# Two-layer graph network on one core: where the weights are prepared during the first pairs, and one aggregation moved

## What was changed

- TensorE: `aggregate_u_high` of a pair's first graph moves from the end of an iteration to behind `xw_high_passes` of the next one. 14 products of ones by ones (128x128, float32) are issued before anything else, and 16 more behind the first `make_G`. `make_v` moves from the iteration of pair 2 to the end of that of pair 0, `spread_max(0)` behind it, and `spread_max(1)` to the first half of pair 2.
- ScalarE: the bounds of W1 go behind `xw_high(1)`, those of W2 behind `x1_high(0)`; the high parts of W1 move from pair 0 to pair 2, and those of W2 stand earlier in pair 2.
- VectorE: W0's low parts go behind `scale_incidence(0)`; W1's scale goes to the end of pair 0 and its low parts to pair 2; those of W2 go ahead of the statistics of pair 2. In every iteration, `stats_h` of a first graph now stands ahead of `residual1`.
- GpSimd: `beta_rows` is filled at once; the block T4N is written into `beta_rows` (not `T_diff`), once v is made.

The diff, cut:

```diff
@@ buffers
-                    T3: T_diff[:, :, :], T2: S..., T4N: T_diff[:, :, :]}
+                    T3: T_diff[:, :, :], T2: S..., T4N: beta_rows (as [P, 2, D])}
@@ gpsimd
             pool.dma_start(scales...)
+            pool.wait_ge(scales_loaded, 16)
+            for k in range(KH):
+                nc.gpsimd.tensor_scalar_mul(beta_rows[:, k, :], ones[:, :], scales[:, 1, k:k + 1]).then_inc(
+                    beta_spread, 1)
...
             pool.wait_ge(T_made, 3)
-            pool.wait_ge(w_lo_done, W1_AT + 4)
+            pool.wait_ge(v_ready, 1)
             nc.gpsimd.tensor_tensor(w1_block[T4N], w1_block[B21], w1_block[T2], ALU.subtract).then_inc(T_made, 1)
-            pool.wait_ge(scales_loaded, 16)
-            for k in range(KH):
-                nc.gpsimd.tensor_scalar_mul(beta_rows[:, k, :], ones[:, :], scales[:, 1, k:k + 1]).then_inc(
-                    beta_spread, 1)
@@ tensor
+            def warm_up(count):
+                for _ in range(count):
+                    nc.tensor.matmul(hx_ps[:, 0:P], ones[:, :], ones[:, :], start=True, stop=True)
+
+            pe.wait_ge(consts, 5)
+            warm_up(14)
             pe.wait_ge(ident_made, 1)
             def iteration(i, e):
                     xw_high_passes(i)
                 if within(i - 6, GRAPHS):
+                    aggregate_u_high(i - 6, 2 * ((e + 1) % 4))
                     aggregate_u_low(i - 6, 2 * ((e + 1) % 4))
...
                     xw_low_passes(i)
+                if is_first(i - 2):
+                    spread_max(1)
                 if within(i - 4, GRAPHS):
                     product_4(i - 4)
                 if within(i, GRAPHS):
                     l0_low_passes(i)
-                if is_first(i - 2):
-                    make_v()
...
                     xw_low_passes(i + 1)
-                if is_first(i - 2):
-                    spread_max(1)
...
                     l0_low_passes(i + 1)
-                if is_first(i):
-                    spread_max(0)
...
                     make_G(i + 2, 0)
+                if is_first(i + 2):
+                    warm_up(16)
+                if is_first(i):
+                    make_v()
+                    spread_max(0)
...
                     product_7(i - 2)
-                if within(i - 4, GRAPHS):
-                    aggregate_u_high(i - 4, 2 * ((e + 2) % 4))
@@ scalar
                     x1_high(i - 1, 1)
+                if is_first(i - 2):
+                    w1_weights_high(0, 4)
...
                     adjT_high(i)
-                if is_first(i):
-                    w1_bound(0)
-                    w1_bound(1)
...
                     xT_high(i + 1, 2 * (e % 2) + 1)
-                if is_first(i):
-                    w1_bound(2)
-                    w1_bound(3)
-                if is_first(i - 2):
-                    w2_bound()
...
                     G_high(i + 1, 2 * e + 1)
+                if is_first(i - 2):
+                    w1_weights_high(4, 7)
...
                     gxA_high(i - 2)
+                if is_first(i - 2):
+                    w2_weights_high()
+                if within(i - 2, GRAPHS):
                     gxB2_high(i - 2)
...
                     sums_high(i - 2)
-                if is_first(i - 2):
-                    w2_weights_high()
...
                     xw_high(i + 1)
                 if is_first(i):
-                    w1_weights_high(0, 4)
+                    w1_bound(0) ... w1_bound(3)
...
                     x1_high(i, 0)
                 if is_first(i):
-                    w1_weights_high(4, 7)
+                    w2_bound()
@@ vector
                     sum_u3(i - 4)
+                    stats_h(i - 4, 0, 0)
+                    stats_h(i - 4, 0, 1)
                 if within(i - 6, GRAPHS):
                     residual1(i - 6, 0, 2 * ((e + 1) % 2), 2 * ((e + 1) % 4))
-                if within(i - 4, GRAPHS):
-                    stats_h(i - 4, 0, 0)
-                    stats_h(i - 4, 0, 1)
...
                     x1_low(i - 1, 1)
+                if is_first(i - 2):
+                    weight_scale(1)
+                    w2_columns()
+                    weights_low(W1_AT, W1_AT + 4)
...
                     xT_low(i + 1, 2 * (e % 2) + 1)
                 if is_first(i - 2):
-                    copy_v()
+                    weights_low(W1_AT + 4, W2_AT)
...
                     sum_4(i - 2)
+                if is_first(i - 2):
+                    weights_low(W2_AT, len(parts))
                 if within(i - 4, GRAPHS):
                     stats_h(i - 3, 1, 1)
...
-                if is_first(i):
-                    weights_low(W1_AT, W1_AT + 4)
...
-                if is_first(i + 2):
-                    weights_low(0, W1_AT)
                 ...
                     scale_incidence(i + 2, 0)
+                if is_first(i + 2):
+                    weights_low(0, W1_AT)
...
                     residual0(i + 1, 2 * (e % 2) + 1)
                 if is_first(i):
                     w1_all()
                     spread_top(0)
...
                     degree_sums(i + 2, 0)
+                if is_first(i):
+                    weight_scale(0)
+                    copy_v()
+                    w2_top()
+                    spread_top(1)
```

More of the change, by code:

```diff
@@ L253, in two_layer_graph_kernel @@
                     T3: T_diff[:, :, :], T2: S[:, :, :].rearrange("p s n -> p (s n)").rearrange(
-                        "p (k n) -> p k n", n=D), T4N: T_diff[:, :, :]}
+                        "p (k n) -> p k n", n=D), T4N: beta_rows[:, :, :].rearrange("p k n -> p (k n)").rearrange("p (k n) -> p k n", n=D)}
         W1_ORDER = [B11, B21, B22, T3, T1, T2, T4N]
@@ L1032, in iteration @@
                     sums_high(i - 2)
-                if is_first(i - 2):
-                    w2_weights_high()
-                if within(i - 2, GRAPHS):
                     scale_e1(i - 2, 2 * ((e + 3) % 4))
@@ L1045, in iteration @@
                 if is_first(i):
-                    w1_weights_high(0, 4)
+                    w1_bound(0)
+                    w1_bound(1)
+                    w1_bound(2)
+                    w1_bound(3)
                 if within(i - 4, GRAPHS):
@@ L1503, in iteration @@
                     node_scale(i - 1, 1, 2 * ((e + 3) % 4) + 1)
+                if is_first(i - 2):
+                    first_node_scale()
                 if within(i, GRAPHS):
                     residual0(i, 2 * (e % 2))
-                if is_first(i - 2):
-                    w2_top()
-                    spread_top(1)
                 if within(i - 2, GRAPHS):
@@ L1517, in iteration @@
                     stats0(i)
-                if is_first(i):
-                    w1_all()
-                    spread_top(0)
                 if within(i - 2, GRAPHS):
@@ L1529, in iteration @@
                     positive_degree(i)
[L1530 to L1534, removed]
                     aggregate0()
@@ L1545, in iteration @@
                     sums_low(i - 2)
-                if is_first(i - 2):
-                    weights_low(W2_AT, len(parts))
                 if within(i, GRAPHS):
@@ L1561, in iteration @@
                     normalise_x1(i, 0)
-                if is_first(i):
-                    weight_scale(0)
                 if within(i - 6, GRAPHS):
@@ L1595, in iteration @@
                     residual0(i + 1, 2 * (e % 2) + 1)
+                if is_first(i):
+                    w1_all()
+                    spread_top(0)
+                if within(i, GRAPHS):
                     node_bias_scale(i, 0, 2 * e)
                     stats0(i + 1)
-                if is_first(i):
-                    weights_low(W1_AT + 4, W2_AT)
                 if within(i + 2, GRAPHS):
```

## The program it belongs to

```python
# layer 0: W is 512 x 1024
agg = einsum('bij,bjf->bif', adj, x) / maximum(adj.sum(-1), 1e-6)
x1  = layernorm(x + relu(concat([x, agg], 2) @ W.T))
# layer 1: H = (adj != 0), w = adj[:, 0, :]
def hypergraph_conv(x, W, b):
    m = Be * (H.T @ (x @ W.T))         # Be = 1 / (nodes per edge)
    return Dn * (H @ m) + b            # Dn = 1 / (H @ w)
h = layer_norm(relu(hypergraph_conv(x1, W1, b1)), gamma, beta)   # 512 -> 1024
y = hypergraph_conv(h, W2, b2) + x1                              # 1024 -> 512
out = layernorm(x1 + y)
```

## Where the time went without the edit

| | before |
|---|---|
| median of 3 runs | 2378.67 us (2376.2 to 2379.35) |
| profiled execution: time, span | 2379.06 us, 2377.3 us |
| PE (TensorE) busy | 2316.5 us, 97% |
| DVE busy | 2092.8 us, 88% |
| ACT busy | 1371.2 us, 58% |
| POOL busy | 1349.5 us, 57% |
| mean granted clock | 0.993 of full |

### Its profile

The page is one execution under the profiler, slowest core; times in us unless marked ns, Lnnn a source line. Parts: engine busy times, 40 slices in busy tenths (PEclk is TensorE's granted clock), DMA queues, the critical chain, the costliest instruction groups (busy, mean ns, idle before and its releaser), DMA issues.

```text
span 2377.3 us, 43678 instructions
## 1 busy us (share of the span) xinstructions
PE 2316.5 (97%) x11540; PEld 1351.0 (57%) x11540; DVE 2092.8 (88%) x5035; ACT 1371.2 (58%) x2349; POOL 1349.5 (57%) x985
## 2 busy tenths in 40 slices
PE   5799999999999999999999999999999999999996
PEld 3455555555555555555655655655655555555552
DVE  5889989888998989989889898888998989899885
ACT  4455555655555555555555555556556556555554
POOL 3555556555556556556556556556565565565563
PEclk9999999999999999999999999999999999999998
DMA  5133333333223223223323323323322332332312
GB/s 190 41 81 84 76 84 85 76 79 89 75 75 93 75 71 97 75 71 95 78 71 89 84 71 89 84 71 82 87 75 77 81 86 75 86 83 76 82 44 62
DMA packets 328776, 192.96 MB, mean 81 GB/s; under 512 B 276720, under 2 KB 293120, under 8 KB 328640
## 3 DMA queue, kind: packets, MB, share of 16 engines
q1 hardware_dynamic: 328384, 190.90, 31.6%
q0 software_dynamic: 256, 0.79, 0.1%
HBM read 90.97 MB, written 33.55 MB: 52 GB/s over the span
## 4 chain that ended last, share of the span: by engine, by line
PE 94%; DVE 0%; issue 0%; ACT 0%; DMA 0%; SPq 0%; DVEq 0%; ACTq 0%
PE uy_ps L681 9%; PE uy_ps L682 9%; PE uy_ps L687 9%; PE xw_ps L474 5%; PE l_ps L474 5%; PE xw_ps L480 5%; PE l_ps L480 5%; PE xw_ps L475 5%; PE l_ps L475 5%; PE hx_ps L502 3%; PE hx_ps L503 3%; PE hx_ps L506 3%; PE hy_ps L502 2%; PE hz_ps L506 2%; PE hz_ps L503 2%; PE hy_ps L506 2%
## 5 line engine op out<-in xcount | busy, mean ns | idle before, releaser
L681 PE MATMUL uy_ps<-w_hi,zT 128*128 128x512 f16 x1024 | 391.0, 382 | 4.3 <-DMA zT<-z_lo 3.5
L682 PE MATMUL uy_ps<-w_lo,zT 128*128 128x512 f16 x1024 | 389.6, 380 | 0.0
L389 POOL TENSOR_TENSOR S<-gxB 128x256 f32<-128x256 f32 x64 | 63.1, 987 | 406.8 <-issue 406.8
L687 PE MATMUL uy_ps<-w_hi,zT 128*128 128x512 f16 x1024 | 242.6, 380 | 0.0
L474 PE MATMUL xw_ps<-w_hi,xT_hi 128*128 128x512 f32 x512 | 221.1, 432 | 0.1
L474 PE MATMUL l_ps<-w_hi,xT_hi 128*128 128x512 f32 x512 | 214.9, 420 | 0.0
L433 POOL TENSOR_SCALAR stage_a<-v_all,dn 128x512 f32<-128x512 f32 x128 | 210.8, 1647 | 0.0
L432 POOL TENSOR_TENSOR stage_a<-x,b_all 128x512 f32<-128x512 f32 x128 | 176.8, 1381 | 59.4 <-DVE stage_a L1364 45.5
L419 POOL TENSOR_TENSOR h<-h,b_all 128x512 f32<-128x512 f32 x64 | 82.5, 1290 | 220.6 <-ACT h L935 220.6
L475 PE MATMUL xw_ps<-w_lo,xT_hi 128*128 128x512 f32 x512 | 204.6, 400 | 0.0
L810 ACT ACTIVATE z_hi<-h,nbh,sdh 128x1024 f16<-128x1024 f32 x128 | 158.4, 1237 | 77.5 <-DVE nbh L1340 75.1
(11 more groups left out here) (197 smaller groups left out, 6643.5 us busy)
## 6 DMA issues: line engine op xcount, KB each, us to landing
x_in<-in_x_pair SPq DMA_DIRECT2D x128, 512.0 KB, 3.6
out<-stage_a SPq DMA_DIRECT2D x128, 256.0 KB, 2.3
adj_in<-in_adj_pair SPq DMA_DIRECT2D x128, 128.0 KB, 2.2
stage_a<-in_W0T SPq DMA_DIRECT2D x4, 512.0 KB, 6.5
stage_a<-in_W2T SPq DMA_DIRECT2D x4, 512.0 KB, 9.3
zT<-z_hi SPq DMA_TRANSPOSE x128, 3.3
zT<-z_lo SPq DMA_TRANSPOSE x128, 3.2
h<-in_W1T SPq DMA_DIRECT2D x2, 512.0 KB, 8.9
```

The source lines that it names most:

```text
L681: nc.tensor.matmul(uy_ps[:, :], zT[:, s, 0, k, :], w2_hi[:, k, :], start=(k == 0), stop=False)
L682: nc.tensor.matmul(uy_ps[:, :], zT[:, s, 0, k, :], w2_lo[:, k, :], start=False, stop=False)
L687: done = nc.tensor.matmul(uy_ps[:, :], zT[:, s, 1, k, :], w2_hi[:, k, :], start=False, stop=(k == KH - 1))
```

## Expected

TensorE was taken to bound the kernel, busy 997.99 of 1000 us. Fill gains of 2 + 10 us, less 3 or 4 given back, made about 8 to 9, nothing in the remaining 2250: 2370.5 us, range 2364 to 2378.

## Timing with the edit

Faster: a run takes 0.66% less time than it did.

The kernel after takes 2361.78 us (median of 4 runs, 2360.91 to 2362.59), the kernel before in the same comparison 2377.43 us (2375.87 to 2379.35): a ratio of 0.9934, 95% interval 0.9918 to 0.9950, or 15.65 us less. The profiled execution took 2360.91 us.

The account below looks back on a forecast made before the run.

Parts of the forecast that it names:

- the term for the loop: TensorE's loop: moving u's aggregation behind the next W0 product and VectorE's swap only change order, 0 us.
- The fill: Start of the kernel, up to about 120 us: the only part that can move, about 8 to 9 us gained.
- The first W0 products: TensorE in the fill: ones end near 15 us, so these start no earlier, but at full clock: 2 us gained.
- enter the second pair: TensorE in the fill: with low parts, a wait and v out of its way, some 10 us further on there.
- given back: Second pair: making W1's and W2's parts there delays the sums that products wait for, costing 3 or 4 us.
- The wait before graph 3's neighbour product: TensorE's 6.67 us wait, from GpSimd's base rows waiting for W2's last low part: shrinks, but stays.
- The rival that did not come: Second pair stalls by all the first gained; VectorE's order adds 0.1 us to 64 pairs: 2383 us; slower had 0.10.

## Looking back

### Why the size was wrong

**The main cause.** The kernel got 15.65 us faster where some 8 were forecast. At the last graph's neighbour product the profiled execution after is 17.2 us ahead of the one before; 10.2 of them come from the loop, and they come from one edit: the high half of u's aggregation of a pair's first graph is moved behind the next W0 product. At its old place it started 0.26 us late in 45 of 64 pairs, since VectorE did not have u's low part ready. The move alone, on the old kernel, took 2370.41 us against 2380.68; everything except the move took 2372.18 us, and gained nothing in the loop (-0.5 us). With the product left in its old place and the low part ready 0.26 us earlier, by two small VectorE operations put behind it, the kernel took 2367.77 us and the gap was gone, which shows that TensorE waited for VectorE's low part. The two passes held up do not read it: they overwrite `uy_ps`, from which VectorE is still making it, so their code waits until it is done.

**The step that failed: the term for the loop, where the moved aggregation was said to "only change order there: 0 us". It brought 10.2 us.** The forecast took the 0 from TensorE's busy time of 997.99 us in 1000. The busy time hides this wait, and so does the list of TensorE's waits, which has no entry from 200 to 2300 us. The block product's last pass started at 984.31 us and is booked as busy for 0.38 us, to 984.69; the passes of such a stream start 0.22 us apart, so the next could have started at 984.52. It started at 984.78. Of the 0.26 us lost, 0.17 lie under the tail of a pass and 0.09 show as idle. The whole loop says the same: of the 10.2 us that went between the neighbour products of graphs 4 and 127, 7.5 had been booked as busy.

By the counted gaps, 45 times 0.26 us is 11.7 us; 10.2 us came out. The four pairs of one trip of the loop took 35.64, 35.90, 35.88 and 36.17 us before and 35.58, 35.64, 35.64 and 36.13 after: the gaps of the second and third pair came back whole, that of the fourth hardly. There another wait took its place. Once a trip VectorE stands idle for some 2.4 us ahead of `adj_norm` (13 times both before and after), and in the kernel after TensorE catches up with it:

```profile
733.34 0.26 DVE L1214 TENSOR_TENSOR adjT_lo<-adj_ps,adjT_hi 128x128 fp32r<-128x128 f32 x1
```

```profile
733.52 0.22 PE L488 MATMUL gx_ps<-G_lo,x_hi 128*128 128x128 f16 x1
733.84 0.46 PE L521 MATMUL adj_ps<-incT_be,incT 128*128 128x130 f32 x2
```

The G product waits for `adjT_lo` and starts 0.32 us behind the pass ahead of it, where 0.05 is usual; this happens in 13 pairs after and in none before, where `adjT_lo` is ready in time. That VectorE's idle time brings this wait about is argued from its place, not tested, and what causes the idle time is open.

The Trainium skill, in "Perfetto Trace Analysis" (Identifying the Most-Contended Engine), says that the busy share of matmuls is no good measure of how close TensorE is to its limit, because its instructions are pipelined. This trace agrees: the busy share rose by 0.11 points (997.99 to 999.10 in 1000), while the lead grew by 4.6 us per 1000 us of the loop (10.2 over 2204). "TensorE: Matmul & The Clock Gate" of the Trainium skill (Back-to-back issue gap) gives about 216 ns as the isolated gap of a 512-column product at full clock, and about 131 ns per product for a sustained stream. The fp16 stream here steps 0.21 to 0.22 us at a granted clock of 1.00, which agrees with the first figure and not with the second, and the measurement decides.

What would have shown the gap beforehand are two starts in the timeline, or the weight load's idle time, 0.56 us in front of the aggregation before the change and 0.27 after it. A single such load in the loop, put against the end of the VectorE operation that its code waits for (984.63 us, load at 984.75), names the wait. The forecast looked at no single instruction of the loop.

**The fill: 8 to 9 us were expected, about 7 came.** The net was nearly right by luck, from terms that were not. The 7.0 us are those of one execution; taking the loop's 10.2 from the 15.65 us between the medians leaves 5.4, and the kernel with everything but the move was 8.5 us faster than before.

- The first W0 products were to start no earlier, but at full clock, for 2 us. They start at 10.29 us instead of 14.44. The forecast had the products of ones end near 15 us, behind a first G product at 14.02; but VectorE now scales graph 0's incidence before, not after, W0's four low parts (5.3 us), so the first G product came at 6.58 us and the ones ended by 10.5. With that order undone and the ones in place the kernel took 2368.99 us, 7.2 us more than the kernel after (5.7 by the ratios to before), and its first W0 product started at 20.45 us, behind 6.33 us of ones. The clock, which the forecast took for the gain, shows no gain that lasts: without the ones the first passes ran half as fast, the first graph was 0.7 us later, the fifth not at all (0.03), and the kernel took 2363.35 us, with a ratio to the kernel before (0.9926) no worse than with them (0.9934).
- TensorE was to enter the second pair some 10 us further on. It entered 8.0 us earlier (34.66 against 42.70 us) and with the 7.03 us of v behind it, 15 us in all.
- Of this 3 or 4 us were to be given back, since the second pair now makes W1's and W2's parts. 8 were: in the second pair TensorE waited, among others, 3.40 us for the scaled adjacency, 2.80 for the layer-1 aggregate, 2.30 for the low part of xw, 2.45 for the low part of the sums and 2.62 at graph 3's neighbour product, while ScalarE and VectorE made all of W1's and W2's parts.
- The wait before graph 3's neighbour product was to shrink, but stay. So it did, 6.67 to 2.62 us. GpSimd's base rows start only when W2's last low part is there and hold the normalisation back by 4.31 us. Most of the shrinking is another wait put in front of it: with W2's parts back behind the sums of the second pair (one run) the 2.45 us vanished, this wait was 6.44 us, and the product came 1.3 us later against the graphs ahead of it.

**The rival that did not come.** The forecast's strongest other way was that VectorE's new order costs the loop 0.1 us a pair and the second pair stalls by all that the first gained. The second did half happen (15 us ahead, 7.0 left); the first cost at most 0.5 us instead of 6.4: with that order in the kernel and the aggregation at its old place, the lead over the kernel before went from 7.88 to 7.39 us over 123 graphs.

### What to carry to other kernels

A TensorE that shows 99.8% busy and no waits can still lose time at every pass of a loop: look at start-to-start steps at the places where its code waits for another engine, and multiply a gap of a quarter of a microsecond by the trips. Read the waits in the code and not only the operands: here the wait was for a buffer to be free to overwrite. The cure is either to put independent work in front of the waiting product, or to put the other engine's operation a few small operations earlier; here either one alone gave the loop's 10 us. In a fill, count the leads at a few common instructions and not the waits: here closing one wait fed the next, while most of an earlier start of the first product went through.

### What the runs showed of the hardware that I had not expected

- A 512-column fp16 pass is booked as busy for 0.38 us and passes start 0.22 us apart, so up to 0.16 us of a wait leave no idle time in the trace. Of the 10.2 us that came off the loop, 7.5 had been booked as busy.
- What products of ones did to the clock hung on the wait behind them. After 5.50 us of them and the first G product at once, the next 16 took 3.73 us at a granted clock of 1.00; where a wait of 6.83 us came between, the same 16 took 6.33 us at a granted clock of 0.55, and delayed the first real product.
- The clock row of the profile stands at 1.00 from the start of the span, also where the steps are those of half clock: the first 28 passes of ones step 0.20 us, the next 32 step 0.12.
- The fill of one and the same code varied by some 3 us between executions (two kernels whose code up to there is that of the kernel before were 1.29 us behind and 1.90 us ahead of it at graph 4). Kernels with the loop's gap closed gained 7.5 to 8.7 us between graphs 32 and 127, so the loop's rate varied by about 1 us in 1700.
